# Two cross-attention layers on one core: weight extremes by PE transposes, chained weight loads, split LayerNorm copies and a new order

## The chip, the core and the metric

The kernel runs on one core of a Trainium2 chip. The metric is the time of one execution on the device in microseconds (us), the median of several runs. PE is the matrix engine (TensorE), DVE VectorE, ACT ScalarE, POOL GpSimd; SP (SyncE) issues all DMAs here. Each engine works through its own list of instructions in order and waits on semaphores for the others.

## The reference

Four batches of x, 512 rows of 256, go through two layers. Layer 0 is a cross-attention block with 16 heads of 16 and a context of 64 rows of 192: LayerNorm on x and on the context, attention, projection, residual, then LayerNorm and an MLP (256 to 1024 to 256, exact GELU). Layer 1 has a self-attention over the 512 rows, a cross-attention over the same context, and a GEGLU feed-forward (256 to 2 x 1024 to 256), each behind a LayerNorm and with a residual. The ten weights of layer 1 are first rounded to 256 levels over the whole tensor:

```python
mn, mx = jnp.min(w), jnp.max(w)
delta = (mx - mn) / 255
zp = jnp.round(-mn / delta)
wdq = (jnp.clip(jnp.round(w / delta) + zp, 0, 255) - zp) * delta
```

All arrays are float32.

## The kernel before

Accuracy: a float32 operand is split into a high part in the matrix engine's fp32r type and the rest as a low part, ACT making the high part (a copy) and DVE the low one (a subtraction); products are the sum of two or three matmuls. Weights of layer 0 are split once (`w0hi`, `w0lo`); those of layer 1 are rounded to integers, which need no low part.

**Order.** `graph()` (from L92) lists the work of all four batches as tasks of one engine each, with an assumed occupation and latency, dependences, and claims on PSUM banks and shared buffers. `order()` (L334) is a list scheduler: it repeatedly starts the ready task with the least rank, which is its start less `LEAN` times its tail (the longest path behind it), plus a number given by hand for each kind and batch (`SHIFT`, L458). What comes out is one list; each engine's program (`program()`, L617) is its own part of this list, in that order. If a task takes longer on the chip than assumed, everything behind it on its engine waits. Where the schedule leaves PE without work for over 0.59 us, `warm` matmuls of the identity fill most of the gap. The eight PSUM banks of 512 columns hold one product each; a wide one (1024 columns) takes two.

**Stages of a batch.** Context (`ctx`, `ck`, `cv`), LayerNorm (`ln`, `lz`, `lb`, `lt`, `ll`), cross-attention of layer 0 (`xa`), LayerNorm, MLP (`mlp0`, `low0`, `down0`), LayerNorm, self-attention (`sa`), LayerNorm, cross-attention of layer 1 (`xb`), LayerNorm, feed-forward (`gate`, `mlp1`, `low1`, `down1`), store. The four batches are interleaved by the scheduler.

**LayerNorm.** DVE takes mean and variance (`ln`), POOL the power -0.5 (L1004, L1007), DVE normalises rows (`lz`, L1519), POOL adds the bias of the coming projection to x (`lb`, L1030), PE transposes (`lt`, L1129), ACT applies gain and bias (L1365) and, in the same task, waits for that and copies the high part (L1368), DVE makes the low part (L1525). The bias rows are broadcast to all partitions by DMA; the first `lb` on POOL waits for all three rows that are loaded at the start (`rows_loaded`). POOL also computes the context's norm (`ctxz`) and spreads the context's keys (`kcb`, L1037).

**Self-attention.** Queries and keys are split, written to scratch in DRAM (`ql`, `kl`, L948) and read back stacked by head (`qr`, `kr`, L964). PE makes the scores once for the row maxima (`max`, L1164; DVE reduces, L1552), the maxima are transposed, sent to DRAM and read back as extra rows of the stack (`nl`, L971; `negr`, L979), and PE makes the scores again with the maximum subtracted (`exp`, L1208), ACT takes the exponential (L1429), and PE multiplies with the values (`val`, L1251) into a bank `pv` that ACT copies out (L1435). The bank `pv` of a group is claimed by the first `exp` of the group. The stacks of batches 1 and 3 lie where layer 0's weights were, so they are filled after the last `down0` of all batches.

**Weights of layer 1.** SP issues the eight small weights as eight DMAs at `raw:0` and, once layer 0's MLP is done in all batches, ff1 (2 MB) and ff2 (1 MB) as two DMAs at `raw:1`, with a semaphore each. DVE takes maximum and negated minimum of each of 14 pieces (`CHUNKS`: eight of 512 columns, six of 1024) per partition (`stats`, L1638). POOL's `partition_all_reduce` (L1048) spreads them over the partitions, once for the small weights and once for the others, DVE derives the scalars (`scal`, L1663 on), and POOL rounds (`round`, L1055, L1059).

**The start.** SP issues, in this order: context 0, x of batch 0, kv, the vectors, q, context 1, x of batch 1, proj, x of batches 2 and 3, w1, w2, and the bias rows bproj, b2 and o1_b.

## Time and profile before

| | us |
|---|---|
| three runs | 712.07, 718.29, 744.28 |
| median | 718.29 |
| the profiled execution | 712.62 |
| its span, first to last instruction | 710.8 |
| mean granted clock of PE, share of full | 0.975 |
| busy: PE, DVE, ACT, POOL | 649.9, 492.1, 415.1, 171.0 |

The rows below come from the profiled execution. In a timeline a line gives start and length in us, the engine, the line of the kernel, the operation, what it writes and reads, and in square brackets how long the engine was idle before it and what ended that ("issue" is nothing that the profile shows). SPq is SyncE's queue of DMA issues. PEclk is the clock granted to PE as a share of 2.4 GHz; it is 1.0 or 0.5 at any moment, and a mean over a stretch. `x4` counts instructions put together.

### The profile page before, as it was taken

The numbers are of one execution on the slowest core, as the hardware profiler recorded it, in microseconds if no ns is written. First come the engines' busy times: TensorE is split into PE (matmuls) and PEld (weight loads), VectorE is DVE, ScalarE is ACT, GpSimd is POOL, SyncE is SP. The second block draws the span as 40 slices with busy tenths as digits, with TensorE's granted clock in tenths as the row PEclk, the third lists the DMA queues.
The fourth block names the chain that finished last, engine by engine and source line by source line (L and its number), as shares of the span: only waits on it lengthen the run. The fifth ranks groups of instructions, "written<-read, shape, count | busy, mean of one in ns | idle before, by whom it ended". The sixth has DMA issues, their size and how long they took to land.

```text
span 710.8 us, 11903 instructions
## 1 busy us (share of the span) xinstructions
PE 649.9 (91%) x4360; PEld 436.5 (61%) x4360; DVE 492.1 (69%) x874; ACT 415.1 (58%) x569; POOL 171.0 (24%) x198
## 2 busy tenths in 40 slices
PE   7699899999989986789978999999999989999997
PEld 7577578986967652335334445568776534685886
DVE  7598764862779356699958896347659994393754
ACT  3555375557654864467746678564642668547453
POOL 3641269511240000012200026762400200040010
PEclk9899999999999999799979999999999999999999
DMA  8310000000473208400570000000074000000001
GB/s 299 104 67 5 2 6 1 9 6 1 131 205 127 89 3 274 84 4 3 160 196 6 3 3 4 1 1 0 32 230 128 32 3 3 1 2 1 0 1 60
DMA packets 20799, 40.67 MB, mean 57 GB/s; under 512 B 2592, under 2 KB 8384, under 8 KB 20224
## 3 DMA queue, kind: packets, MB, share of 16 engines
q1 hardware_dynamic: 20744, 39.91, 18.7%
q8 instruction: 37, 0.61, 0.4%
q14 instruction: 18, 0.15, 0.1%
HBM read 24.93 MB, written 14.97 MB: 56 GB/s over the span
## 4 chain that ended last, share of the span: by engine, by line
PE 63%; DVE 15%; DMA 7%; ACT 6%; issue 5%; SPq 2%; POOL 1%; DVEq 0%; POOLq 0%; ACTq 0%
PE banks L1072 20%; PE banks L1251 11%; PE banks L1311 9%; PE banks L1208 5%; DVE negmax L1552 5%; PE banks L1164 3%; ACT probs L1429 3%; PE banks L1222 3%; PE banks L1179 3%; PE banks L1261 2%; PE banks L1090 2%; PE banks L1129 2%; DMA q_sa<-qx_rows 2%; DMA rows<-in_rows_dram 2%; DMA q_stack<-q_sa 2%
## 5 line engine op out<-in xcount | busy, mean ns | idle before, releaser
L1429 ACT ACTIVATE probs<-banks 128x1024 f32<-128x1024 f32 x160 | 159.6, 1023 | 71.3 <-PE banks L1208 49.4
L1552 DVE TENSOR_REDUCE negmax<-banks 128x2 f32<-128x1024 f32 x128 | 152.1, 1217 | 36.2 <-PE banks L1164 36.2
L1630 DVE TENSOR_TENSOR hid_lo<-hid,hid_hi 128x512 fp32r<-128x512 f32 x64 | 45.8, 716 | 54.3 <-ACT hid_hi L1453 54.3
L1030 POOL TENSOR_TENSOR x<-x,rows 128x256 f32<-128x256 f32 x80 | 62.1, 806 | 83.7 <-DVE rowz L1519 77.1
L1208 PE MATMUL banks<-q_stack,k_stack 50*128 50x512 f32 x256 | 62.8, 493 | 16.9 <-ACT probs L1429 8.0
L1004 POOL TENSOR_SCALAR vareps<-meanvar 128x4 f32<-128x4 f32 x20 | 6.4, 320 | 269.3 <-DVE meanvar L1511 262.4
L1251 PE MATMUL banks<-probs,vx 128*32 128x512 f32 x512 | 70.0, 619 | 0.0
L1164 PE MATMUL banks<-k_stack,q_stack 48*128 48x512 f32 x256 | 57.5, 467 | 10.7 <-issue 3.8
L1208 PEld LDWEIGHTS banks<-q_stack,k_stack 50*128 50x128 f32 x256 | 26.3, 193 | 65.5 <-issue 63.3
L1453 ACT CAST hid_hi<-hid 128x512 fp32r<-128x512 f32 x64 | 39.7, 620 | 30.2 <-DVE hid L1623 29.3
L1072 PE MATMUL banks<-hiT,wn_b 128*128 128x512 f32 x128 | 52.9, 414 | 1.0 <-DVE k_parts L1543 0.5
L1072 PE MATMUL banks<-loT,wn_b 128*128 128x512 f32 x128 | 50.6, 395 | 0.0
L1164 PEld LDWEIGHTS banks<-k_stack,q_stack 48*128 48x128 f32 x256 | 25.6, 193 | 39.4 <-issue 35.3
L1557 DVE TENSOR_REDUCE negmax<-banks 128x16 f32<-128x1024 f32 x32 | 38.5, 1220 | 13.5 <-PE banks L1179 13.3
L1445 ACT ACTIVATE hid<-banks,vec 128x512 f32<-128x512 f32 x32 | 22.0, 687 | 34.1 <-PE banks L1072 33.9
L1365 ACT ACTIVATE full_t<-banks,vec 128x512 f32<-128x512 f32 x40 | 31.1, 776 | 16.9 <-PE banks L1129 16.6
L1090 PE MATMUL banks<-ident 128*128 128x128 f32 x240 | 38.8, 315 | 1.8 <-POOL ident L992 1.8
L1090 PEld LDWEIGHTS banks<-ident 128*128 128x128 f32 x240 | 35.1, 225 | 7.1 <-issue 4.3
L1311 PE MATMUL banks<-w_mlp_hi,hid_hi 128*128 128x256 f32 x128 | 38.0, 297 | 0.7 <-DVE hid_lo L1630 0.7
L1525 DVE TENSOR_TENSOR loT<-full_t,hiT 128x512 fp32r<-128x512 f32 x40 | 30.8, 772 | 10.3 <-ACT hiT L1368 10.1
L1448 ACT ACTIVATE hid<-banks,vec,qs 128x512 f32<-128x512 f32 x32 | 24.8, 777 | 19.8 <-PE banks L1072 19.8
L1311 PE MATMUL banks<-w_mlp_hi,hid_lo 128*128 128x256 f32 x128 | 36.3, 283 | 0.0
(181 smaller groups left out, 1473.0 us busy)
## 6 DMA issues: line engine op xcount, KB each, us to landing
q_stack<-q_sa SPq DMA_DIRECT2D x32, 192.0 KB, 4.3
k_stack<-k_sa SPq DMA_DIRECT2D x32, 192.0 KB, 4.2
k_sa<-k_parts SPq DMA_DIRECT2D x8, 512.0 KB, 4.1
q_sa<-qx_rows SPq DMA_DIRECT2D x8, 512.0 KB, 3.2
x<-in_x_dram SPq DMA_DIRECT2D x4, 512.0 KB, 5.8
raw<-in_w_dram SPq DMA_DIRECT2D x2, 1024.0 KB, 10.3
raw1a<-in_w_dram SPq DMA_DIRECT2D x8, 256.0 KB, 4.2
k_sa<-k_parts SPq DMA_DIRECT2D x8, 256.0 KB, 4.7
```

The lines of the kernel that those rows point to most:

```text
L1030: nc.gpsimd.tensor_tensor(xs[b][:, t, :], xs[b][:, t, :], rows[:, r, :], ALU.add).then_inc(S(f"biased{b}"), 1)
L1072: last = nc.tensor.matmul(out_, lhs, rhs, start=(i == 0), stop=(i == len(pairs) - 1))
L1090: nc.tensor.matmul(o[:, 0:128], ident[:], ident[:], start=True, stop=True)
L1164: mm = nc.tensor.matmul(o[:, par, :], q_stack[b % 2][r:r + 3 * HD, hp, t * 128:t * 128 + 128], k_stack[b % 2][r:r + 3 * HD, hp, :], start= ...
L1208: mm = nc.tensor.matmul(o[:, par, :], k_stack[b % 2][r:r + 3 * HD + 2, hp, kt * 128:kt * 128 + 128], q_stack[b % 2][r:r + 3 * HD + 2, hp, ...
L1251: mm = nc.tensor.matmul(bank(pv)[VW * j:VW * j + VW, :], lhs, rhs, start=(kt == 0), stop=last, tile_position=(r, VW * j))
L1311: mm = nc.tensor.matmul(o, a_, w_, start=(m == 0 and i == 0 and t % 2 == 0), stop=(m == M - 1 and i == len(ps_) - 1), skip_group_check=True)
L1429: nc.scalar.activation(probs[:, first % NP:first % NP + 2, :], o, ACT.Exp, scale=SCALE).then_inc(release((st, b)), 1)
L1453: nc.scalar.copy(hid_hi[:, m % 2, :], hid[work(LNS[int(name[-1])][-1], b)][:, m % 2, :]).then_inc(S("hid_hi"), 1)
L1552: nc.vector.tensor_reduce(negmax[b][:, t, c:c + 3:2], o, AX.X, ALU.max, negate=True).then_inc(release((st, b)), 1)
L1557: nc.vector.tensor_reduce(negmax[b][:, 2 * t2:2 * t2 + 2, :].rearrange("p i (r c) -> p r i c", r=2)[:, :, :, 4 * m:4 * m + 4], o.rearrange ...
L1630: nc.vector.tensor_tensor(hid_lo[w][:, m % 2, :], hid[w][:, m % 2, :], hid_hi[:, m % 2, :], ALU.subtract).then_inc(S("hid_lo"), 1)
```

## The change

Seven things change.

- The extremes are spread by PE: the per-partition extremes are transposed into a bank (`ext`), DVE reduces them to one value per row of the transposed block, PE transposes that value broadcast along 128 columns back (`spread`), and DVE copies it to `allext` ahead of the scalars. The all-reduces go.
- The weights of layer 1 come in 14 DMAs, one for each piece, on one semaphore; SP waits for each before it issues the next. `raw:8`, the first of ff1, waits for layer 0's MLP as `raw:1` did.
- bproj is loaded ahead of x of batch 1, context 1 comes behind that x, b2 and o1_b ahead of w1. Each bias step waits for its own row.
- ACT's high copy of LayerNorm is a task of its own (`lh`), which the scheduler can place.
- The bank `pv` is claimed by the first `val` of a group instead of the first `exp`; the scheduler now makes an `exp` wait for the `val` two units before it.
- Assumed times change: SP's loads, sends and row trips, the wide products, `val`.
- `LEAN`, the rule for PE following PE, and all numbers of `SHIFT` change, so every engine's order is new.

```diff
+HALVES = ((0, QSMALL), (QSMALL, NCH))
...
-    r0 = add(SP_, "raw:0", 0, 3.4, 6.0, [(ACT_, "cv:xa", 1)])
...
-    r1 = add(SP_, "raw:1", 0, 0.8, 12.0, [(PE, f"down0:{M - 1}", b) for b in range(B)])
...
+    after = [(ACT_, "cv:xa", 1)]
+    for n in range(NCH):
+        if n == QSMALL:
+            after = after + [(PE, f"down0:{M - 1}", b) for b in range(B)]
+        small = n < QSMALL
+        after = [add(SP_, f"raw:{n}", 0, 0.5, 3.0 if small else 4.0, after)]
+        add(DVE_, f"stats:{n}", 0, 1.25 if small else 2.35, DVE_LAT, after)
...
-            add(ACT_, key, b, 1.3, ACT_LAT, [(PE, key, b)] + ([(ACT_, f"lt{k}:0", b)] if f else []), free=[(key, b)])
+            add(ACT_, key, b, 0.72, 0.15, [(PE, key, b)], free=[(key, b)])
+            add(ACT_, f"lh{k}:{f}", b, 0.52, ACT_LAT, [(ACT_, key, b)] + ([(ACT_, f"lh{k}:0", b)] if f else []))
...
-                add(SP_, lo_, b, 0.9, 2.5, [(DVE_, lo_, b)], give=[("parts", kind, m, b)] if kind == "k" else [])
+                add(SP_, lo_, b, 0.95, 3.6, [(DVE_, lo_, b)], give=[("parts", kind, m, b)] if kind == "k" else [])
                 for h2 in range(2):
-                    add(SP_, f"{res}:{h2}", b, 0.9, 3.5, [(SP_, lo_, b)] + (gone if kind == "q" else
+                    add(SP_, f"{res}:{h2}", b, 0.95, 3.7, [(SP_, lo_, b)] + (gone if kind == "q" else
...
-LEAN = 0.134
+LEAN = 0.072
...
-                ready[a] = max(finish[d] for d in tasks[a][2])
+                ready[a] = max(finish[d] - (tasks[d][1] + LOAD if a[0] == d[0] == PE else 0.0) for d in tasks[a][2])
...
             load_w0("q")
+            load_row("bproj", "row_bproj_loaded")
+            load_x(1)
             load_context(1)
-            load_x(1)
             load_w0("proj")
             load_x(2)
             load_x(3)
+            for name in ("b2", "o1_b"):
+                load_row(name, f"row_{name}_loaded")
             load_w0("w1")
             load_w0("w2")
...
+                    n = int(rest[0])
+                    i, a, w_ = CHUNKS[n]
+                    if n == QSMALL:
                         for b_ in range(B):
                             filled(sp, ("acc0:1", b_))
+                    if n:
+                        sp.wait_ge(S("raw1_loaded"), 16 * n)
+                    o = OFF1[QN[i]] + a
+                    loaded(raw1_of(i)[0][:, a:a + w_], w1_in[:, o:o + w_], "raw1_loaded")
...
-                nc.gpsimd.partition_all_reduce(allext[:], ext[:], 128,
...
+                elif name == "ext":
+                    i = int(rest[0])
+                    n0, n1 = HALVES[i]
+                    pe.wait_ge(S(f"extremes{i}"), 2 * (n1 - n0))
+                    o = claim(pe, (st, b))
+                    nc.tensor.transpose(o[0:2 * (n1 - n0), 0:128], ext[:, 2 * n0:2 * n1], ident[:]).then_inc(done((st, b)), 1)
+                elif name == "spread":
+                    i = int(rest[0])
+                    drained(pe, (f"ext:{i}", b))
+                    o = claim(pe, (st, b))
+                    n = 2 * (HALVES[i][1] - HALVES[i][0])
+                    nc.tensor.transpose(o[:, 0:n], prods[0:n, 3:4].broadcast_to([n, 128]), ident[0:n, 0:n]).then_inc(
+                        done((st, b)), 1)
...
                     inst, qd, kt, jp = rest[0], int(rest[1]), int(rest[2]), int(rest[3])
-                    if kt == 0 and jp == 0:
-                        claim(pe, ("pv", inst, b, qd))
...
                     pv = ("pv", inst, b, qd)
+                    if kt == 0:
+                        claim(pe, pv)
...
-                    drained(act, (st, b))
+                elif name == "lh":
+                    inst, f = rest[0], int(rest[1])
+                    w = work(inst, b)
+                    drained(act, (f"lt:{inst}:{f}", b))
                     nc.scalar.copy(hiT[w][:, f, :], full_t[w][:, f, :]).then_inc(S(f"hiT{b}"), 1)
...
+                elif name == "ext":
+                    i = int(rest[0])
+                    n = 2 * (HALVES[i][1] - HALVES[i][0])
+                    o = filled(dve, (st, b))
+                    nc.vector.tensor_reduce(prods[0:n, 3:4], o[0:n, 0:128], AX.X, ALU.max).then_inc(release((st, b)), 1)
...
+                    o = filled(dve, (f"spread:{half_}", b))
+                    nc.vector.tensor_copy(allext[:, 0:2 * m_], o[:, 0:2 * m_]).then_inc(release((f"spread:{half_}", b)), 1)
```

## Rows read from the trace of the kernel before

**Rows 1.** The page, part 1: busy us, share of the span, instructions.
```profile
PE 649.9 (91%) x4360; PEld 436.5 (61%) x4360; DVE 492.1 (69%) x874; ACT 415.1 (58%) x569; POOL 171.0 (24%) x198
```

**Rows 2.** Windows: stretch, length; busy PE, PEld, DVE, ACT, POOL; PEclk, DMA share, GB/s.
```profile
75.00:90.00 15.00, 12.49 (x114) 8.10 (x114) 11.78 (x26) 5.50 (x8) 4.53 (x7) 1.00 0.00 1
196.00:206.00 10.00, 6.96 (x36) 4.94 (x35) 6.36 (x17) 4.13 (x7) 4.66 (x6) 0.83 0.79 202
268.00:300.00 32.00, 20.70 (x120) 7.49 (x118) 18.74 (x21) 14.37 (x16) 1.06 (x1) 0.84 0.71 198
300.00:345.00 45.00, 41.15 (x264) 21.00 (x264) 43.04 (x68) 31.40 (x42) 7.27 (x10) 1.00 0.06 22
345.00:375.00 30.00, 25.17 (x138) 11.38 (x136) 21.27 (x27) 18.58 (x24) 3.27 (x5) 0.83 0.68 184
```

**Rows 3.** Chain of waits, 0 to 50 us: start, length, what.
```profile
9.43 11.05 DMA rows<-in_rows_dram
```

**Rows 4.** Timeline, POOL and PE, 12 to 30 us: start, length, instruction, [idle before].
```profile
12.75 1.17 POOL L1007 TENSOR_TENSOR rstd<-vareps,half 128x4 f32<-128x4 f32 x1
...
20.54 5.53 POOL L1030 TENSOR_TENSOR x<-x,rows 128x256 f32<-128x256 f32 x8 [6.62 <-DMA rows<-in_rows_dram]
...
28.25 0.63 PE L1100 MATMUL banks<-ident,ctx_z 128*96 128x128 f32 x2 [5.90 <-DVE ctx_z L1488]
```

**Rows 5.** Timeline, POOL and PE, 74 to 90 us.
```profile
76.79 0.47 POOL L1048 PARTITION_ALL_REDUCE allext<-ext  x1 [7.21 <-DVE ext L1639]
...
83.97 0.19 POOL L1004 TENSOR_SCALAR vareps<-meanvar 128x4 f32<-128x4 f32 x1 [6.71 <-issue]
...
86.78 0.66 PE L1129 MATMUL banks<-ident,rowz 128*128 128x128 f32 x4 [2.10 <-DVE rowz L1519]
```

**Rows 6.** Timeline, SyncE and PE, 264 to 300 us.
```profile
268.27 3.64 SPq L964 DMA_DIRECT2D k_stack<-k_sa  x8
...
271.95 0.33 SPq L971 DMA_DIRECT2D n_sa<-negT  x1
...
272.44 0.83 SPq L870 DMA_DIRECT2D raw1b<-in_w_dram  x2
...
277.70 0.57 SPq L979 DMA_DIRECT2D q_stack<-n_sa  x2
...
285.38 0.80 PE L1208 MATMUL banks<-q_stack,k_stack 50*128 50x512 f32 x2 [6.18 <-issue]
...
289.70 0.79 PE L1164 MATMUL banks<-k_stack,q_stack 48*128 48x512 f32 x2 [1.52 <-DMA q_stack<-q_sa]
```

**Rows 7.** SyncE's timeline, one earlier row round trip.
```profile
253.73 0.28 SPq L971 DMA_DIRECT2D n_sa<-negT  x1
255.19 0.54 SPq L979 DMA_DIRECT2D q_stack<-n_sa  x2
```

**Rows 8.** Timeline, PE, near 200 and 361 us.
```profile
200.48 0.50 PE L1164 MATMUL banks<-k_stack,q_stack 48*128 48x512 f32 x2 [3.04 <-issue]
...
361.86 0.51 PE L1072 MATMUL banks<-wn_a,hiT 128*128 128x256 f32 x1 [3.34 <-DVE k_parts L1543]
```

**Rows 9.** The page, part 6: KB each, median us from issue to landing.
```profile
x<-in_x_dram SPq DMA_DIRECT2D x4, 512.0 KB, 5.8
...
raw1a<-in_w_dram SPq DMA_DIRECT2D x8, 256.0 KB, 4.2
```

**Rows 10.** Groups by line: busy us, mean ns of one | idle before, releasers.
```profile
L1429 ACT ACT_TABLE_LOAD x9 | 11.5, 1283 | 0.5 <-PE banks L1251 0.4
...
L1368 ACT CAST hiT<-full_t 128x512 fp32r<-128x512 f32 x40 | 24.8, 620 | 1.3
...
L1208 PE MATMUL banks<-q_stack,k_stack 50*128 50x512 f32 x256 | 62.8, 493 | 16.9 <-ACT probs L1429 8.0 <-issue 6.2 <-DVE negmax L1552 2.1
...
L1552 DVE TENSOR_REDUCE negmax<-banks 128x2 f32<-128x1024 f32 x128 | 152.1, 1217 | 36.2 <-PE banks L1164 36.2
```

**Rows 11.** Rounding of ff1 and ff2: count, ns min/median/max, first and last start.
```profile
L1055 POOL TENSOR_SCALAR raw1b<-raw1b,qs x12: 687/694/702, 432.8 to 479.8; 128x512 f32<-128x512 f32 x12
```

## What the change does to the time: the prediction

> **What bounds the kernel now.** I read the page's busy shares first. TensorE (PE) is busy for 649.9 of the 710.8 us of the span [rows 1], so only 61 us of it are idle, and the first question is where those lie. The windows by stage answer that. From 268 to 300 us PE is busy for 20.70 of 32 us and its granted clock is 0.84, a mean of the two levels 2.4 and 1.2 GHz; from 345 to 375 us it is 25.17 of 30 at 0.83; around 200 us 6.96 of 10 at 0.83; from 75 to 90 us 12.49 of 15 [rows 2]. Between 300 and 345 us another engine sets the pace: DVE is busy for 43.04 of 45 us there [rows 2]. Then I read the chain of waits for what ends last ahead of these holes, and the timeline around each. Four holes have a nameable cause.
>
> (a) The chain begins with an 11.05 us DMA of bias rows [rows 3]. POOL, done with its norm at 13.92 us, waits 6.62 us for it, adds the bias to two batches in 5.53 us, and only then does the context norm that PE needs: PE stands still for 5.90 us [rows 4].
>
> (b) After the all-reduce of the weight extremes POOL does nothing for 6.71 us before an ordinary norm step, and PE waits 2.10 us for the rows normalised with it [rows 5].
>
> (c) At 272.44 us two DMAs of 3 MB (ff1, ff2) are issued between the two halves of a round trip for the softmax maxima [rows 6]. The first half takes from 271.95 to 277.70, that is 5.75 us; the same round trip without that load took 1.46 us [rows 7]. The second half is issued at 277.70 and PE's next exp product comes at 285.38, after 6.18 us of idleness; the stack for batch 1 lands for the product at 289.70, with 1.52 us more [rows 6].
>
> (d) PE waits 3.04 us at 200 for stacks and 3.34 us at 361 for the parts buffer [rows 8].
>
> **The change part by part.** The sum is made against the profiled execution, 712.6 us (span 710.8 us and 1.8 around it). The three shown runs have their median 5.7 us above that and one far above; a difference under about 2% could not be told from no change here.
>
> *First bias row early.* bproj is now the sixth load SyncE issues instead of the thirteenth; b2 and o1_b move in front of w1 and w2, and each bias waits for its own row. Before, the 16 DMAs of the start were issued by 9.43 us [rows 3]; the row is now the seventh, so issued at some 4.1 us (estimate: 9.43 x 7/16). With the measured 11.05 us it lands at 15.2, and with the 5.8 us that 512 KB of x need [rows 9] at 9.9, before POOL is free. So POOL gains 5.4 to 6.6 us, and the context norm, kcb and the first max products with it. The row now stands ahead of x(1) and context(1); it delays them by its own 128 KB, under 1 us. PE's 5.90 us stall goes, and behind it DVE's own work (w1's low part) is next late, which moves along. PE has little idle time after that [rows 1], so the gain is passed on. I take 6.0 (bounds 0 and 6.6).
>
> *Extremes by PE.* POOL's 6.71 us go, and with them the PE hole of 75 to 90 us: 15 - 12.49 = 2.5 us. The second all-reduce serves a rounding that begins at 432.8 us [rows 11]; I give it nothing. Added are four PE transposes, two of which took 0.63 us [rows 4], so 1.3 us, and a small DVE reduce and copy in each half. But PE now has two waits in each half for DVE (the stats, then the reduce between the two transposes), and everything behind on PE is held. If DVE is in a wide max, one wait is up to 1.22 us [rows 10], so four are at most 4.9 us; nothing, where both engines are ready. I take the gain at 2.5 and the waits, with those that SyncE gets, at -2.0.
>
> *Weights in 14 chained chunks.* For ff1 and ff2 512 KB are in flight instead of 3 MB. Both halves of the row round trip come back to what they were without the load: 5.75 - 1.46 = 4.3 us on the first; on the second 285.38 - 277.70 = 7.7 us against some 2 (estimate: the other half's 1.46 and a start), 5.6 us. Together 9.9; the PE idle there, 6.18 and 1.52, bounds what is seen as stall (7.7), and the lost clock, 0.16 of 32 us, adds at most 5.1. I take 9.5 (bounds 0 and 12.8). The weights themselves come later: six chunks at 5.8 us [rows 9] are 35 us, from 272 to some 308, and the rounding that waits for them begins at 432.8 [rows 11], so nothing is late by it. The eight small chunks, at 4.2 us each [rows 9], end some 34 us after the first; the first self-attention product that rests on them is at 200 us [rows 8].
>
> The price is on SyncE's queue: each chunk's wait for the one before holds every stack, row or context load that stands behind it. The planner now gives a chunk 4.0 us and the loads 3.6 to 3.7 instead of 2.5 to 3.5.
>
> The Trainium skill, "DMA: Bandwidth & Descriptors", "Anatomy of one DMA", speaks against this part: a DMA pays about 2 us whatever its size, so a chain pays it 14 times. By its fit 512 KB would take 3.2 us (an estimate from that page), where this trace has 5.8 for that size among other loads [rows 9]; by the page the third rival's five waits below would be 16 us instead of 29 and end at 720, by the row at 733, and I price it by the row.
>
> *True transfer times, new order.* (d) is 6.4 us of idle PE, and the clock of 0.83 in both places [rows 2] costs 1.7 and 5.1 us more of PE time, not all of it on the path. A planner that knows that parts and stacks take about 4 us, as a DMA of 256 KB does here [rows 9], can put other PE work there. I take 4.0 (bounds -4, as new holes of the same kind can open, and 12).
>
> *LN in two pieces, product banks later.* ACT waits only 1.3 us in all before the second LN pass, so the split frees a bank 0.6 us earlier and little more. PE's exp products were idle 16.9 us in all, 8.0 of these for ACT's exps [rows 10]; which of them were for a product bank the trace doesn't say. I take 2.0 (bounds -2, if the low part comes later, and 8).
>
> *The new order as such* can't be read from this trace. I take nothing for it and 12 us to either side.
>
> Sum: 6.0 + 2.5 - 2.0 + 9.5 + 4.0 + 2.0 = 22.0; 712.6 - 22.0 = 690.6, so 691 us.
>
> **Rivals.** *First, the gains end at a gate (no change).* All of batch 1's stacks wait for the last product of layer 0's MLP, whose stack load is issued at 268.27 in 3.64 us [rows 6]; from 300 us DVE is 96% busy [rows 2]. If that gate is what counts, part (c) brings idle time and no more, and the new order gives (d) back elsewhere: only 6.0 + 2.5 remain, about 704 us. For it speaks DVE's share; against it that DVE is busy only 18.74 of 32 us in the hole [rows 2], so it can start earlier.
>
> *Second, more than that.* ACT loads its exp table nine times at 1.283 us on one line alone [rows 10], where exp and GELU alternate while PE waits on ACT. An order that keeps them apart, with all of (c) and (d) and their clock (12.8 + 6.4 + 6.0 + 2.5 = 27.7) and ten table loads on the path (12.8), would save 40: about 672 us.
>
> *Third, SyncE's queue (slower).* If the ff chunks stand in the order among batch 1's or 0's rows and stacks, five waits of up to 5.8 us hold those: 29 us on the path that (c) shows to be PE's. With (c) and (d) lost and only 8.5 gained, 712.6 - 8.5 + 29 = 733 us. It decides for slower over 2% from about 23 us of such holds, four of the five. Against it: the planner has a chunk's time within 2 us of the trace's, so a hold is more likely 2 than 6.
>
> *Fourth, the holes move.* Nothing of the new order's 12 us to the bad side is seen yet; with 22 of gains this is 712.6 - 22 + 12, near 703, in the same class as the first.
>
> **How the numbers follow.** The forecast, 680 to 698: 0.50. The second rival: 0.21, nearly all under 680. The first and the fourth: 0.20, within 2%. The third: 0.09, of which 0.08 beyond 2% slower. Faster by over 2% (under 698.4 on the profiled time) is then 0.71, within 2% 0.21, slower 0.08. The range leaves a tenth out at each end: 674 to 712.
>
> **What would show it.** Right: POOL's first bias starts before 15 us and PE's first context of batch 1 near 22; no all-reduce, and no 6 us of POOL ahead of a norm step; no PE idle over 3 us between 260 and 300 us and DMA rows of maxima within 2 us of issue; a granted clock of 1.00 there. Wrong: SyncE in the table of waits with raw loads of over 15 us in all ahead of stacks; PE waiting for DVE's extremes for more than 1 us; a new PE hole with the clock at its lower level in the self-attention stage; DVE busy no earlier than before after 300 us.

## The result, and the profile after

The changed kernel takes 689.17 us (median of 4 runs, 687.41 to 691.35) against 717.52 us before (4 runs beside it): a ratio of 0.963, 95% interval 0.957 to 0.970. The ratio leaves out one of the four runs before, at 744.28 us, which lies about 4% above the others. The forecast was 691.0 us, range 674 to 712. The time is within 2 us of the forecast; the experiments show that it is not made of the terms that the forecast added up.

The page of the changed kernel, part 1 (busy us, share, instructions), answers to [rows 1]:

```profile
PE 645.6 (94%) x4396; PEld 441.0 (64%) x4396; DVE 495.8 (72%) x878; ACT 402.6 (59%) x563; POOL 169.1 (25%) x196
```

The span is 685.6 us, so 40 us of PE are idle where 61 were. PE's busy time is about the same (645.6 and 649.9), and DVE's and POOL's too; ACT's is 12.5 us shorter, of which six table loads fewer make 7.7. The change takes out mostly waiting, not work.

The windows of the changed kernel, for four of the stretches of [rows 2], with the same columns:

```profile
75.00:90.00 15.00, 15.00 (x117) 11.08 (x117) 11.00 (x28) 10.52 (x15) 3.25 (x4) 1.00 0.01 2
268.00:300.00 32.00, 31.41 (x235) 27.36 (x234) 24.98 (x49) 15.31 (x27) 7.43 (x9) 1.00 0.42 113
300.00:345.00 45.00, 38.75 (x238) 19.95 (x238) 38.80 (x51) 22.82 (x31) 4.80 (x6) 0.91 0.51 144
345.00:375.00 30.00, 27.60 (x165) 11.66 (x164) 27.16 (x40) 21.79 (x27) 4.03 (x6) 0.91 0.61 169
```

From 268 to 300 us PE is now busy for 31.41 of 32 us at full clock, where it was 20.70 at 0.84: the large hole is gone from there. From 300 to 345 us it is worse than before, 38.75 against 41.15 and at 0.91 instead of 1.00: part of the hole has moved on. A stretch of time holds other work in the two kernels, so these lines say where idle time lies, not what one stage costs.

The timeline of the changed kernel at the start (POOL and PE; start, length, instruction, idle before in brackets) answers to [rows 4]:

```profile
15.54 2.90 POOL L1038 TENSOR_TENSOR x<-x,rows 128x256 f32<-128x256 f32 x4
...
23.10 0.38 PE L1101 MATMUL banks<-ident,ctx_z 128*96 128x128 f32 x2
```

POOL's first bias begins at 15.54 instead of 20.54 us and waits for no DMA; PE's context of batch 1 comes at 23.10 instead of 28.25 with no stall ahead of it.

SyncE's timeline of the changed kernel at batch 1's stacks and the large chunks answers to [rows 6]:

```profile
290.19 1.76 SPq L977 DMA_DIRECT2D q_stack<-q_sa  x4
292.12 3.62 SPq L977 DMA_DIRECT2D k_stack<-k_sa  x8
...
296.26 0.43 SPq L962 DMA_DIRECT2D q_sa<-qx_rows  x1
305.38 1.74 SPq L977 DMA_DIRECT2D q_stack<-q_sa  x4
307.29 5.67 SPq L883 DMA_DIRECT2D raw1b<-in_w_dram  x2
318.21 0.30 SPq L984 DMA_DIRECT2D n_sa<-negT  x1
319.69 0.55 SPq L992 DMA_DIRECT2D q_stack<-n_sa  x2
```

The write of the maxima (318.21, read back from 319.69) takes 1.48 us, as in [rows 7]; two later ones, behind stack loads, take 4.28 and 4.38 us. The eight stack loads that went out at 268.27 before [rows 6] now go out at 292.12, since layer 0's MLP ends later. Behind them a write of query parts, issued at 296.26, lands at 305.4, and this is the new hole. The DVE and PE lines of the timeline there:

```profile
305.59 1.38 DVE L1536 TENSOR_SCALAR rowz<-x,meanvar,rstd 128x256 f32<-128x256 f32 x4 [2.21 <-DMA q_sa<-qx_rows]
```
```profile
308.25 0.50 PE L1178 MATMUL banks<-k_stack,q_stack 48*128 48x512 f32 x2 [3.30 <-DVE negmax L1569]
```

DVE waits 2.21 us for the write, because its next LayerNorm rows overwrite what is being written out; its maxima stand behind these rows, and PE behind the maxima, for 3.30 us.

The largest difference is in where layer 0's and layer 1's MLP lie. One tile's instructions, first the kernel before (count, ns min/median/max, first and last start):

```profile
L1311 PE MATMUL banks<-w_mlp_lo,hid_hi x128: 274/279/415, 101.7 to 267.9; 128*128 128x256 f32 x128
...
L1072 PE MATMUL banks<-hiT,wn_b x128: 392/394/504, 479.3 to 702.2; 128*128 128x512 f32 x128
```

then the changed kernel:

```profile
L1325 PE MATMUL banks<-w_mlp_lo,hid_hi x128: 274/279/284, 93.0 to 289.8; 128*128 128x256 f32 x128
...
L1073 PE MATMUL banks<-hiT,wn_b x128: 392/394/504, 420.6 to 677.0; 128*128 128x512 f32 x128
```

Layer 0's MLP starts 9 us earlier and ends 22 us later; layer 1's starts 59 us earlier. In PE's list the first maximum of batch 1 stands two places behind the last of batch 0 before the change, and 66 places behind it after. So PE has MLP and other products to do while DVE takes maxima and while batch 1's stacks are on their way; before, there is one product between the two.

### The profile page after: what moved, and what is told of

It reads as the page before. It is cut to its first block, busy times and chain, and to the rows that moved or that the text cites. A ratio compares the mean times of both kernels' runs of the same rounds, so it can differ in the third digit from the quotient of the medians.

```text
span 685.6 us, 11997 instructions
## 1 busy us (share of the span) xinstructions
PE 645.6 (94%) x4396; PEld 441.0 (64%) x4396; DVE 495.8 (72%) x878; ACT 402.6 (59%) x563; POOL 169.1 (25%) x196
## 4 chain that ended last, share of the span: by engine, by line
PE 71%; DVE 16%; POOL 3%; issue 3%; DMA 2%; ACT 2%; SPq 1%; DVEq 0%; ACTq 0%; POOLq 0%
PE banks L1073 22%; PE banks L1265 13%; PE banks L1325 9%; DVE negmax L1569 7%; PE banks L1220 6%; PE banks L1178 4%; PE banks L1091 3%; PE banks L1275 3%; PE banks L1193 2%; PE banks L1143 2%; PE banks L1234 2%; POOL wn_a L1060 2%; PE banks L1284 1%; PE banks L1202 1%; DVE rowz L1536 1%
## 5 line engine op out<-in xcount | busy, mean ns | idle before, releaser
L1446 ACT ACTIVATE probs<-banks 128x1024 f32<-128x1024 f32 x160 | 155.5, 1024 | 51.2 <-PE banks L1220 38.5
L1569 DVE TENSOR_REDUCE negmax<-banks 128x2 f32<-128x1024 f32 x128 | 150.3, 1218 | 27.3 <-PE banks L1178 27.1
L1265 PE MATMUL banks<-probs,vx 128*32 128x512 f32 x512 | 73.3, 647 | 1.4 <-ACT probs L1446 0.9
L1220 PE MATMUL banks<-q_stack,k_stack 50*128 50x512 f32 x256 | 55.7, 486 | 7.2 <-DVE negmax L1569 5.3
L1220 PEld LDWEIGHTS banks<-q_stack,k_stack 50*128 50x128 f32 x256 | 24.4, 198 | 53.5 <-issue 52.2
L1178 PEld LDWEIGHTS banks<-k_stack,q_stack 48*128 48x128 f32 x256 | 24.1, 189 | 46.2 <-issue 43.5
L1611 DVE RECIPROCAL rsum<-banks 128x16 f32<-128x16 f32 x48 | 12.0, 249 | 43.5 <-PE banks L1275 43.5
L1091 PE MATMUL banks<-ident 128*128 128x128 f32 x272 | 40.4, 297 | 1.6 <-POOL ident L1005 1.6
L1536 DVE TENSOR_SCALAR rowz<-x,meanvar,rstd 128x256 f32<-128x256 f32 x80 | 31.6, 459 | 9.6 <-POOL rstd L1020 5.7
```

The lines of the kernel that those rows point to most:

```text
L1091: nc.tensor.matmul(o[:, 0:128], ident[:], ident[:], start=True, stop=True)
L1178: mm = nc.tensor.matmul(o[:, par, :], q_stack[b % 2][r:r + 3 * HD, hp, t * 128:t * 128 + 128], k_stack[b % 2][r:r + 3 * HD, hp, :], start= ...
L1220: mm = nc.tensor.matmul(o[:, par, :], k_stack[b % 2][r:r + 3 * HD + 2, hp, kt * 128:kt * 128 + 128], q_stack[b % 2][r:r + 3 * HD + 2, hp, ...
L1265: mm = nc.tensor.matmul(bank(pv)[VW * j:VW * j + VW, :], lhs, rhs, start=(kt == 0), stop=last, tile_position=(r, VW * j))
L1446: nc.scalar.activation(probs[:, first % NP:first % NP + 2, :], o, ACT.Exp, scale=SCALE).then_inc(release((st, b)), 1)
L1536: nc.vector.tensor_scalar(rowz[w][:, t, :], xs[b][:, t, :], meanvar[b][:, t, 0:1], rstd[b][:, t:t + 1], ALU.subtract, ALU.mult).then_inc(S ...
```

## Experiments

Each run's ratio is to runs of the kernel before on the same chip; where I turn one into us, it is the ratio's distance from 1 times the median of those runs. A difference between two experiments is safe only where their intervals part.

### One edit at a time in the old order

The bias row alone: the loads of the start and a semaphore for each row.

```diff
             load_w0("q")
+            load_row("bproj", "row_bproj_loaded")
-            load_context(1)
             load_x(1)
+            load_context(1)
-            for name in ("bproj", "b2", "o1_b"):
-                load_row(name, "rows_loaded")
```

> The kernel before, with one edit: the first bias row is loaded fifth on SyncE, with a semaphore of its own for each row; every order is the old one. My theory (step a): the 5.90 us in which PE stands at 22 us goes, because POOL's first bias then starts before 15 us, and the time falls by 6 us (5 to 6.6), ratio 0.991. Rival: PE is held there by the second batch's context, which now queues behind the row, or loses the gain at the next wait of the start: the time falls by 2 us or less, ratio 0.997 or more. Tell-tale: the wait of PE ahead of its first operation of batch 1, and where PE stands at 40 us.

Measured: 711.98 us, ratio 0.998 (0.994 to 1.003). The theory's 0.991 lies outside; no gain can be told from none.

The large chunks alone:

```diff
+                        n = max(int(rest[0]), QSMALL)
+                        if n > QSMALL:
+                            sp.wait_ge(S("raw1_ff"), 16 * (n - QSMALL))
+                        loaded(raw1_of(i)[0][:, a:a + w_], w1_in[:, o:o + w_], "raw1_ff")
+for n, at in ((9, ("negr:sa:2", 0)), (10, ("qr:sa:1:1", 1)), (11, ("negr:sa:3", 0)), (12, ("negr:sa:0", 1)), (13, ("negr:sa:1", 1))):
+    put((SP_, f"raw:{n}", 0), (SP_, *at))
```

> The kernel before, with one edit: the six large chunks of the second half of the weights (3 MB) are no longer issued together at about 268 us, but one at a time, each issued when the one ahead has landed, spread in SyncE's order between the round trips of batches 0 and 1; all other orders are the old ones. My theory (step c): the holes of PE at 270 to 300 us (4.3 and 5.6 us) come from these loads sharing the DMA engines with the small round trips of the row maxima, and the time falls by 8 to 10 us, ratio 0.987. Rival: the round trips of batch 1's stacks (2.3 MB that have to move at the same place) fill the engines just as well, the hole stays, and SyncE now waits for chunks ahead of them: between no change and 5 us slower, ratio 1.000 to 1.007. Tell-tale: the write of a maxima row and its way back, 5.75 us beside the loads before, 1.5 us without.

Measured: 710.21 us, ratio 0.994 (0.990 to 0.998): 4.3 us (1.4 to 7.2), about half the term; neither the theory's 0.987 nor the rival's 1.000 lies in the interval. Its SyncE timeline, then PE's:

```profile
268.28 3.64 SPq L976 DMA_DIRECT2D k_stack<-k_sa  x8
271.96 0.33 SPq L983 DMA_DIRECT2D n_sa<-negT  x1
272.45 0.35 SPq L878 DMA_DIRECT2D raw1b<-in_w_dram  x1
277.80 0.54 SPq L991 DMA_DIRECT2D q_stack<-n_sa  x2
```
```profile
279.68 0.50 PE L1220 MATMUL banks<-q_stack,k_stack 50*128 50x512 f32 x2 [0.50 <-issue]
...
284.89 0.79 PE L1176 MATMUL banks<-k_stack,q_stack 48*128 48x512 f32 x2 [3.00 <-DMA q_stack<-q_sa]
```

With one chunk of 512 KB behind it instead of 3 MB, the first half of the round trip still takes 277.80 - 271.96 = 5.84 us; in [rows 6] it was 5.75. What stands ahead of it are the eight stack loads (1.5 MB, issued in the 3.64 us before), as the rival had it. The trace of the kernel before has a second such write, at 355.19 us, behind four stack loads and two writes and with nothing issued behind it until it is back:

```profile
352.46 1.74 SPq L964 DMA_DIRECT2D q_stack<-q_sa  x4
...
355.19 0.82 SPq L971 DMA_DIRECT2D n_sa<-negT  x1
360.26 0.55 SPq L979 DMA_DIRECT2D q_stack<-n_sa  x2
```

It takes 5.07 us, so a write of this kind is slow without any weights behind it. The second half of the trip is what the chain shortens: PE's next exp product comes 1.88 us after the read is issued (279.68 - 277.80) and PE is idle for 0.50 us, where [rows 6] had 7.68 and 6.18. What is left is the wait for batch 1's stack of queries, 3.00 us where it was 1.52. The two waits together fall from 7.70 to 3.50 us, that is by 4.2 us, as the time does.

The extremes by PE alone:

```diff
+for st, bank, at in (("ext:0", 7, ("max:xa:1:0", 2)), ("spread:0", 4, ("out1:xa:1", 1)),
+                     ("ext:1", 7, ("max:sa:6:3", 1)), ("spread:1", 4, ("exp:sa:2:1:1", 2))):
+    put((PE, st, 0), (PE, *at))
+for i, at in ((0, ("max:xa:1:0", 2)), (1, ("max:sa:6:2", 1))):
+    ORDER.remove((POOL_, f"extr:{i}", 0))
+    put((DVE_, f"ext:{i}", 0), (DVE_, *at))
```

> The kernel before, with one edit: the two all-reduces of POOL over the partitions are replaced by a PE transpose, a DVE maximum, a second PE transpose and a DVE copy each, placed by hand in the old orders of PE and DVE. My theory (step b): POOL's 6.71 us around 77 to 84 us go, of which 2.5 us lie on the path of the time: ratio 0.9965. Rival: the all-reduce was beside the path, and the two PE instructions that now wait for DVE hold PE by 1 to 5 us in all: ratio 1.001 to 1.007.

Measured: 715.26 us, ratio 0.9995 (0.996 to 1.003): no gain that can be told from none. POOL's idle time is gone, and PE's hole is nearly as large as in [rows 5], for another reason. PE's timeline there:

```profile
80.89 0.20 PE L1140 MATMUL banks<-ident,prods 16*128 16x16 f32 x1 [0.39 <-DVE negmax L1576]
...
85.11 0.96 PE L1241 MATMUL banks<-qx_rows,kcb 64*128 64x512 f32 x6 [1.67 <-DVE allext L1672]
```

PE now waits 1.67 us at 85 us, by the trace for DVE's copy of the spread extremes, which frees the bank. In the second half it waits 1.0 us ahead of the first new transpose and 0.9 ahead of the second, so that the new waits make 4.0 us.

### All four together, in the old order

The three edits above, and the product bank claimed at the first `val`.

> The kernel before, with four edits together: the bias row early, the six large chunks one at a time, the extremes by PE, and the product banks claimed at the first value product instead of at the first exponent product. The planner's numbers, LN's ACT work and the order of everything else stay the old ones. My theory: the edits add up, 6.0 + 9.5 + 2.5 + 1 us, ratio 0.973, and what is left to the changed kernel (0.963) is the order and LN's two pieces. Rival: most of the 28 us of the change come from the new order, which keeps PE fed in places that these edits don't touch, and the four together give 8 us or less, ratio 0.989 or more.

Measured: 708.73 us, ratio 0.991 (0.987 to 0.995): 6.3 us (3.4 to 9.1). The rival's bound, 0.989 or more, holds; the theory's 0.973 lies outside the interval. The three edits by themselves gave 1.1, 0.4 and 4.3 us, 5.8 together. At the start the timeline of this run says where the gain of the row went (DVE, then PE):

```profile
25.19 1.09 DVE L1511 TENSOR_SCALAR ctx_z<-ctx_rows,ctx_mv 128x192 f32<-128x192 f32 x1 [2.25 <-POOL ctx_mv L1028]
26.20 3.12 DVE L1498 TENSOR_TENSOR w_mlp_lo<-raw,w_mlp_hi 128x2048 fp32r<-128x2048 f32 x1
```
```profile
26.42 0.40 PE L1110 MATMUL banks<-ident,ctx_z 128*96 128x128 f32 x2 [1.47 <-DVE ctx_z L1511]
...
30.58 1.65 PE L1202 MATMUL banks<-kcb,qx_rows 64*128 64x256 f32 x24 [1.53 <-DVE qx_rows L1566]
```

The one wait of 5.90 us has become three of 1.3 to 1.5 us, two of them shown. In the old order DVE splits a large weight (3.12 us) ahead of the queries that PE needs: while POOL was waiting for the row that cost nothing, now it stands on the path.

### Seven moves of DVE's order by hand

The four edits again, and seven entries of DVE's list moved; the second half's two new transposes and DVE's reduce between them move with the scans that they wait for.

```diff
+for st, at in (("w0lo:3", ("neg:xa", 0)), ("stats:8", ("neg:sa:3", 1)), ("stats:9", ("ll:b2:1", 0)), ("stats:10", ("neg:sa:0", 2)),
+               ("stats:11", ("ql:xb:1", 0)), ("stats:12", ("neg:sa:1", 2)), ("stats:13", ("ol:sa:1", 1))):
+    ORDER.remove((DVE_, st, 0))
+    put((DVE_, st, 0), (DVE_, *at))
```

> The kernel before with the four edits of the run that held them all (0.991), and seven moves in VectorE's old order by hand: the 3.1 us split of the first large MLP weight goes behind the first batch's maxima, and the statistics of the six large chunks (12 scans of 1.1 us) go from between batch 1's row maxima to behind them, one at a time between batch 2's. Theory A: the four edits give little in the old order because VectorE is what comes last once the waits for POOL and for DMAs are gone: it stands on the split at 26 to 29 us, and at 300 to 318 us on scans and maxima. With the scans out of the way the first place gives 2 to 3 us and the second 6 to 10: ratio 0.980 (0.975 to 0.985). Theory B: batch 2's stage is bound by VectorE too, and takes back what batch 1's gives: ratio 0.988 to 0.992.

Measured: 730.17 us, ratio 1.019 (1.011 to 1.027): about 20 us slower than the run above, and both theories fall. A window of PE in this run (busy, count, granted clock, DMA share, GB/s):

```profile
385.00:420.00 35.00, 31.27 (x170) 0.79 0.01 3
```

and a piece of its chain of waits (start, length, what):

```profile
361.21 3.49 DVE negmax L1580 x3
365.11 1.13 DVE ext L1672
366.23 1.12 DVE ext L1673
```

Batch 2's maxima leave DVE no room for scans either: the pair shown stands on the chain with its 2.25 us, and others behind it. The granted clock of 0.79, a mean of 2.4 and 1.2 GHz, holds from 385 to 450 us and makes PE itself slower there (in the run above it was 0.94 from 385 to 420 and 1.00 from 420 to 450). The move of the weight's split is not what costs: the last of layer 0's MLP starts at 265.1 us here and at 265.7 in the run above, and layer 1's MLP 20 us later than there. Seven entries of one engine's list, moved without the lists of the engines that follow it, cost about three times what the four edits give.

### One part undone in the changed kernel

The transfers of the start as before, each row with its own semaphore:

> The changed kernel with one part undone: the transfers of the start stand in the old sequence (second context ahead of the second batch of x, the rows last), each row keeping its own semaphore; the orders of all engines are the new ones. The four edits in the old order gave a ratio of 0.991 together, so theory A: the early row pays only in an order that puts work behind it, and the changed kernel loses 6 us (4 to 9) without it, because POOL's first bias goes from 15.5 back to about 22 us and PE stands at its first batch-1 work: 695 us, ratio 0.972. Theory B: the row is worth as little here as in the old order (0.998 there), the new order's filling of the start does not rest on it: 689 to 691 us, ratio 0.965 or less.

Measured: 692.94 us, ratio 0.967 (0.960 to 0.974); the changed kernel has 0.963 (0.957 to 0.970), and the intervals overlap. The medians are 3.8 us apart, so neither theory is settled by the time. POOL does wait again, and PE hardly does (POOL, then PE, of this run's timeline):

```profile
19.36 3.29 POOL L1037 TENSOR_TENSOR x<-x,rows 128x256 f32<-128x256 f32 x4 [4.57 <-DMA rows<-in_rows_dram]
...
24.12 0.40 PE L1100 MATMUL banks<-ident,ctx_z 128*96 128x128 f32 x2 [1.39 <-DVE ctx_z L1504]
```

4.57 us of POOL's waiting make 1.39 us of PE's, where 6.62 made 5.90 in [rows 4]: in the new order POOL adds the bias to four blocks ahead of the context norm, not to eight.

All six large chunks issued at the place of the first:

```diff
-                    if n:
-                        sp.wait_ge(S("raw1_loaded"), 16 * n)
+                    elif n == QSMALL:
+                        for m_ in range(QSMALL, NCH):
+                            i, a, w_ = CHUNKS[m_]
+                            loaded(raw1_of(i)[0][:, a:a + w_], w1_in[:, OFF1[QN[i]] + a:OFF1[QN[i]] + a + w_], f"raw1_{m_}")
```

> The changed kernel with one part undone: at the place of the first large chunk all six are issued, with a semaphore each, and the other five places issue nothing; orders as in the changed kernel. Theory A: the loads share the DMA engines with the maxima's round trips at 318 and 330 us, these go from 1.5 to 5.7 us as before the change, PE stands twice for 3 to 5 us, and the time is 7 us longer: 696 us, ratio 0.973. Theory B: the hole at 305 us is there already, and the values and maxima that the new order puts there cover the longer round trips as the old order gave most of the chunks' gain back by 396 us: no more than 2 us longer, ratio 0.966 or less.

Measured: 688.34 us, ratio 0.961 (0.955 to 0.968): theory B; theory A's 0.973 lies outside, and no gain of the chain of the large chunks can be told from none here. SyncE's timeline of this run:

```profile
312.72 2.74 SPq L883 DMA_DIRECT2D raw1b<-in_w_dram  x6
324.90 0.30 SPq L990 DMA_DIRECT2D n_sa<-negT  x1
326.38 0.55 SPq L998 DMA_DIRECT2D q_stack<-n_sa  x2
```

The next row trip comes 9.4 us behind the last of the six and takes 1.48 us. The new order has no round trip beside these loads, chained or not.

LayerNorm's ScalarE work in one piece (the copy right behind the affine step, `lh` left with nothing to do):

> The changed kernel with one part undone: ScalarE makes the high half of a LayerNorm's transposed block right behind the affine step, as before the change, and the later place of the copy in its order holds nothing; all else as in the changed kernel. Theory A: the copy in its own place lets exponents go ahead of it; in one piece ScalarE waits out the latency of its own write 32 times and the exponents behind it come later: 2 us longer (0 to 5), ratio 0.966. Theory B: ScalarE is 59% busy and the exponents have slack, nothing that can be measured: ratio 0.963.

Measured: 691.14 us, ratio 0.965 (0.958 to 0.971). The medians differ by the 2 us of theory A, and the intervals overlap: not settled.

### The fourth corner: the new order with the edits undone

The three edits above together, with the eight small chunks in one burst too, and the extremes by POOL's all-reduce again; the order and the later product banks stay.

```diff
+for i in range(2):
+    ORDER[ORDER.index((PE, f"ext:{i}", 0))] = (POOL_, f"extr:{i}", 0)
+    ORDER.remove((DVE_, f"ext:{i}", 0))
+    ORDER.remove((PE, f"spread:{i}", 0))
```

> The changed kernel with nearly all its edits undone and its order kept: the transfers of the start and the bias rows as before, the weights' second halves in two bursts (eight small loads, two large ones), the extremes by POOL's all-reduce at the place where the order has the first PE transpose, LayerNorm's ScalarE work in one piece; what stays of the change is the order of the engines and the later claim of the product banks. It is the fourth corner beside the kernel before, the four edits in the old order (0.991) and the changed kernel (0.963). Theory A: order and edits add up, so that the order alone gives about 20 us and the edits 6 to 7 in either order: 695 us (691 to 699), ratio 0.972. Theory B: the order was made for the edits, and without them PE stands at the old waits in a less forgiving order: 704 us or more, ratio 0.985 or more.

Measured: 695.9 us, ratio 0.973 (0.967 to 0.979): theory A. The order, with the product banks, gives 19.5 us (14.9 to 24.0); the edits give 6.3 in the old order and, by the medians, 6.7 in the new one, where the intervals overlap.

| | old order | new order |
|---|---|---|
| without the edits | 1 | 0.973 |
| with the edits | 0.991 | 0.963 |

(The product banks are claimed late in both entries of the new order and in the lower entry of the old one.) The same shows in the window of PE from 240 to 300 us: the kernel before, the four edits in the old order, the new order without the edits, and the changed kernel:

```profile
240.00:300.00 60.00, 45.97 (x266) 0.89 0.42 120
```
```profile
240.00:300.00 60.00, 48.83 (x289) 0.89 0.38 94
```
```profile
240.00:300.00 60.00, 58.04 (x382) 0.97 0.11 42
```
```profile
240.00:300.00 60.00, 58.47 (x402) 0.97 0.26 74
```

In this window the edits fill 2.9 us of PE's idle time, the order 12.1. In this corner one of the edits is seen to matter more than in the old order, the all-reduce (POOL's timeline, then PE's table of waits from 80 to 125 us):

```profile
88.55 0.47 POOL L1064 PARTITION_ALL_REDUCE allext<-ext  x1 [5.45 <-issue]
96.01 0.19 POOL L1020 TENSOR_SCALAR vareps<-meanvar 128x4 f32<-128x4 f32 x1 [6.99 <-issue]
```
```profile
PE banks L1145 <- DVE rowz L1535: 3.4, 1, 3.4
```

Behind the all-reduce POOL does nothing for 6.99 us, as for the 6.71 of [rows 5], and PE waits 3.4 us. The edits' share in the new order is there early: the first product with `w_mlp_lo` starts at 101.0 us in this corner, at 96.5 with the late row alone and at 93.0 in the changed kernel.

### What carries the order

Both kernels with an empty table of hand numbers (`SHIFT`); costs, graph and `LEAN` stay each kernel's own.

> The changed kernel with the table of hand numbers empty: the order is the one that the planner makes from its costs and its graph alone, which have the change's transfer times, chunks and two LayerNorm pieces. Theory A: the graph and the truer transfer times carry the 20 us of the order, the table only smooths it: 700 us or less, ratio 0.975 or less. Theory B: the table carries them, and without it the order is a plain greedy one: 715 to 745 us, ratio 1.00 to 1.04.

> The kernel before with its table of hand numbers empty, as the other side of the run on the changed kernel. Theory A (the graph and the transfer times carry the change's gain): this one is at least 15 us slower than the changed kernel without its table, about 725 us, ratio 1.01. Theory B (the table carries it): the two without a table are within 8 us of each other, whatever their level, ratio 1.01 to 1.04.

Measured: 772.32 us, ratio 1.082 (1.073 to 1.091), for the changed kernel without its table; 788.71 us, 1.101 (1.092 to 1.109), for the one before. Both are far worse than either theory had it. The table is worth 83 us in the changed kernel (772.3 - 689.2) and about 75 in the old (788.7 - 714.1). The two without a table differ by 16.4 us, which is theory A's sign and size at another level, so the table doesn't carry the gain alone.

The end that `order()` itself plans (`END`) says where the rest lies. The spans are those of the profiled executions:

| | planned end, us | span on the chip, us | behind the plan, us |
|---|---|---|---|
| kernel before | 667.3 | 710.8 | 43.5 |
| changed kernel | 669.9 | 685.6 | 15.7 |
| before, no table | 749.0 | 789.1 | 40.1 |
| changed, no table | 751.5 | 769.4 | 17.9 |

The new plan is no shorter than the old by its own assumed times, with the table or without; the chip keeps to it better, by 28 and 22 us. What of that is the transfer times, the graph, `LEAN` or the edits is open.

### A version that is faster still

One move in SyncE's list of the changed kernel:

```diff
+at = ORDER.index((SP_, "kr:sa:0:1", 1))
+ORDER.insert(at + 1, ORDER.pop(ORDER.index((SP_, "ql:sa:1", 1))))
```

> The changed kernel with one move in SyncE's order: the write of the second half of batch 1's query parts goes out behind the first four stack loads of the keys instead of behind all eight. In the changed kernel this write takes from 296.3 to 305.4 us, VectorE waits 2.2 us for it and PE then stands 3.3 us at 305 to 308, with a half-speed clock until about 320. Theory A: the write lands at about 300 us, the hole goes, and with it 3.3 us and some of the 5 us that the low clock costs: 5 us shorter, 684 us, ratio 0.956. Theory B: the DMA engines are full from 290 to 304 us whatever the sequence, the second half of the key stack comes later by what the write comes earlier, and the hole moves: within 1.5 us of the changed kernel, ratio 0.961 to 0.965.

Measured: 684.15 us, ratio 0.956 (0.950 to 0.962), the lowest of all; the medians are 5.0 us apart, the interval overlaps the changed kernel's (0.957 to 0.970) at its end. SyncE's and DVE's lines of its timeline:

```profile
299.59 0.43 SPq L964 DMA_DIRECT2D q_sa<-qx_rows  x1
300.19 3.69 SPq L979 DMA_DIRECT2D k_stack<-k_sa  x4
307.45 1.73 SPq L979 DMA_DIRECT2D q_stack<-q_sa  x4
```
```profile
308.77 1.37 DVE L1538 TENSOR_SCALAR rowz<-x,meanvar,rstd 128x256 f32<-128x256 f32 x4
```

The write is on SyncE's list ahead of four of the stack loads and DVE's rows no longer wait. It does not land at once, as theory A had it: it has landed by 307.45 us, 7.9 us after its issue. That is 12.0 us behind the first stack load (295.42 in this run), where it was 15.2 in the changed kernel. PE's longest wait there is 1.0 us instead of 3.30. The windows of 20 us that begin 20 us behind the first stack load, the changed kernel first:

```profile
310.00:330.00 20.00, 18.73 (x114) 8.88 (x112) 16.60 (x28) 10.48 (x18) 2.04 (x2) 0.84 0.36 108
```
```profile
315.00:335.00 20.00, 18.73 (x132) 9.92 (x124) 18.98 (x29) 13.47 (x20) 2.04 (x2) 1.00 0.37 109
```

PE is busy for 18.73 us in both, but does 132 matmuls instead of 114 in it, at a clock of 1.00 instead of 0.84. In the changed kernel the clock is at its upper level up to 308 us and at the lower from 310 to 316. Here the stall of 3.3 us costs itself and the slow clock behind it. Elsewhere the clock is no better than before: over the whole profiled execution it is 0.969 here and 0.972 in the changed kernel.

## Why the prediction was right, and where its steps were wrong

The time was right, 691.0 against 689.17, by luck, because two errors cancel: the named edits were priced at 18 us and gave 6 to 7, and the order was priced at 4 and gave 19.5.

- *First bias row early* (6.0): what happens on POOL and PE is nearly as forecast, 15.54 and 23.10 us for "before 15" and "near 22". The term was mis-sized: 1.1 us in the old order (0.998, not told from nothing) and 3.8 by the medians in the new, not settled either. The step that failed is "DVE's own work (w1's low part) is next late, which moves along": in the old order it doesn't move along; it becomes the wait.
- *Extremes by PE* (2.5, less 2.0): 0.4 us (0.9995) in the old order, close to the 0.5 of both terms, but not told from nothing. The new waits, taken at 2.0, make 4.0 where the order was not made for them; in the changed kernel the table of PE's waits has no line for them at all.
- *Weights in 14 chained chunks* (9.5): 4.3 us in the old order, none that can be told in the new (0.961 without the chain of the large ones). The step that failed is that both halves of the row round trip come back without the 3 MB. The second did (7.68 to 1.88 us); the first took 5.84 us beside one chunk. Taking 9.5 for a stall of 7.7 also put nothing on what PE waits for next, batch 1's stack of queries, and that wait grew from 1.52 to 3.00. What I had compared with, the 1.46 us of [rows 7], differs from [rows 6] in the stack loads ahead as well as in the chunks behind; the write at 355.19 us in the same trace would have told the two apart. The eight small chunks were not tried by themselves.
- *True transfer times* (4.0) and *the new order as such* (0, within 12 to either side): together 19.5 us with the product banks (14.9 to 24.0), where the two terms make 4, with 24 as the sum of their bounds to the good side. The step that failed is that nothing was taken for the order because it can't be read from the trace of before: from 268 to 300 us none of PE, DVE and ACT was busy for more than two thirds [rows 2], and PE waited for a round trip and stacks that are issued behind the last of layer 0's MLP [rows 6]. What other work of PE could lie in the time that these loads need was there to be looked for, and I did not.
- *LN in two pieces, product banks later* (2.0): the first is 2.0 by the medians, not settled; the second was not tried by itself. One reading under this term is wrong: the kernel before already releases the bank with the affine step (L1365), so the split frees it earlier in the plan alone, not on the chip.

Of the signs that I had named, the clock of 1.00 from 268 to 300 us and the absence of a PE idle over 3 us from 260 to 300 came as forecast, POOL and PE at the start nearly so, and the row trip of this stage, which now comes at 318 us, takes 1.48 us; but these signs could not tell the order from the edits: the fourth corner, which has the order without the edits, has PE busy for 32.00 us from 268 to 300 us, at 1.00. Two signs of the other side came too, the hole at 305 us and SyncE's waits for raw loads.

The rivals: the first, that the gains end at a gate, is what happened to the edits (0.991, four together). The third had the mechanism partly right: SyncE waits for raw loads for 21.5 us in all (13.4 in five waits and 8.1 in two), above the 15 that I had named as a sign, the longest 5.0 us; but without the waits of the six large chunks no difference can be told, so these hold nothing that counts; the five among the small chunks were not undone by themselves. The fourth is seen at 305 us, a new hole with the clock at its lower level behind it, and costs about the 5 us that the last version gets back. The second, an order that fills more of (c) and (d), was nearest in mechanism, at half its size; by the groups ACT loads a table 14 times instead of 20, and what these six loads of 1.283 us are worth was not tried.

On a load's own length, [rows 9] were the wrong rows: they are medians of loads issued together, and the chunks go one at a time. The page's part 6 of the changed kernel:

```profile
raw1b<-in_w_dram SPq DMA_DIRECT2D x6, 512.0 KB, 3.5
...
raw1a<-in_w_dram SPq DMA_DIRECT2D x8, 256.0 KB, 2.7
```

They take 3.5 and 2.7 us where I took 5.8 and 4.2. The Trainium skill, "DMA: Bandwidth & Descriptors", "Anatomy of one DMA", fits a DMA that GpSimd issues with a fixed part of about 2 us and the rest by size, 3.2 us for 512 KB as an estimate from it. These loads are SyncE's, which that fit does not cover; this trace agrees with it within a tenth. By that the third rival would have been priced at 16 us and not 29, as the prediction said beside it.

## What to carry to other kernels

In a kernel whose engines each follow a fixed list, a removed wait pays only as far as the next instruction in the other lists is ready: price it as the distance to the next late engine, not as the stall itself (here about a third of the price was left). A plan made of assumed times is worth what the chip keeps of it: compare its planned end with the span. For a new order, set the stretches in which no engine is busy against the bound engine's work that could lie there. Before a transfer is blamed on what stands behind it in the queue, look at what stands ahead.

## What the runs showed of the hardware that was not expected

A write of 16 KB behind eight stack loads of 192 KB took as long with 0.5 MB issued behind it (5.84 us) as with 3 MB (5.75 us). With nothing behind it, it took 5.07 us behind four stack loads and two writes and 4.28 behind four stack loads (351.10 us in the changed kernel), against 1.48 with none of these. In these traces what was ahead of it in the queue set its time, and how much came behind did not. And the clock: in one pair of traces the granted clock is 0.84 over 20 us behind a stall of PE of 3.30 us, and 1.00 without the stall, at the same busy share of PE. In the three runs with one part undone the stall is 3.4 to 4.1 us and the clock from 300 to 320 us 0.82 or 0.83; in the fourth corner a stall of 4.50 us is followed by 0.64 for 4 us and then 1.00.
